# Maxima over keys taken by VectorE from both score banks through turned 32x32 blocks

**Profiler page.** One profiled execution on the slowest core, in us unless ns is written; L12 is line 12 of the kernel. 1 busy time (PEld: TensorE's weight loads), 2 busy tenths in 40 slices (PEclk: granted clock), 3 DMA queues, 4 the chain that ended last, 5 costly groups with the idle time before them and its releaser, 6 DMA issues.

```text
span 431.2 us, 24610 instructions
## 1 busy us (share of the span) xinstructions
PE 394.2 (91%) x10334; PEld 329.1 (76%) x10334; DVE 387.9 (90%) x690; ACT 379.8 (88%) x751; POOL 333.3 (77%) x410
## 2 busy tenths in 40 slices
PE   0899999787999999999999999999999989998975
PEld 0355555676888888888889888888888888887765
DVE  5988988677899899999999999999999989999896
ACT  2798898388999999999999999999999999998830
POOL 8668768438686888888898989888888878887670
PEclk9999999899999999999999999999999999999999
DMA  6665745933312425526262426252443523453597
GB/s 138 169 195 141 112 95 135 204 94 89 69 36 67 77 61 90 105 44 110 43 120 52 91 52 91 65 78 63 83 84 61 102 42 72 76 99 68 103 227 202
DMA packets 154070, 42.09 MB, mean 98 GB/s; under 512 B 117824, under 2 KB 151144, under 8 KB 153832
## 3 DMA queue, kind: packets, MB, share of 16 engines
q1 hardware_dynamic: 142736, 37.89, 43.2%
q10 hardware_dynamic: 11224, 2.62, 3.0%
HBM read 21.09 MB, written 16.27 MB: 87 GB/s over the span
## 4 chain that ended last, share of the span: by engine, by line
PE 68%; DVE 4%; SPq 4%; issue 3%; ACT 1%; DMA 1%; POOL 1%; DVEq 0%; ACTq 0%; POOLq 0%
PE ps_s L1093 13%; PE ps_s L1208 13%; PE ps_s L1088 12%; PE ps_o L1110 12%; PE ps_t L1199 10%; PE ps_r L1136 7%; SPq L226 3%; DVE mx L1319 1%; SPq L208 1%; DVE mcol L1363 1%; PE ps_s L1183 1%; DMA y_dram<-big 1%; ACT big L1283 1%; POOL big L945 1%; DVE xr L1405 1%
## 5 line engine op out<-in xcount | busy, mean ns | idle before, releaser
L945 POOL TENSOR_TENSOR big<-p,big 128x512 f16<-128x512 f32 x128 | 148.2, 1158 | 53.3 <-ACT big L1283 50.2
L1363 DVE TENSOR_REDUCE mcol<-ps_t 128x4 bf16<-128x512 bf16 x128 | 87.9, 687 | 18.5 <-PE ps_t L1199 17.1
L1093 PE MATMUL ps_s<-by_q_room,e 96*128 96x64 f16 x2048 | 103.5, 192 | 0.9 <-issue 0.9
L1088 PE MATMUL ps_s<-qbd,kst 96*128 96x128 f16 x1024 | 99.6, 219 | 2.9 <-PEq L319 2.5
L1239 ACT ACTIVATE xr<-ps_s 128x512 bf16<-128x512 f32 x128 | 83.0, 649 | 13.3 <-PE ps_s L1093 12.7
L1323 DVE TENSOR_TENSOR big<-ps_y,big 128x512 f16<-128x512 f32 x128 | 88.2, 689 | 3.8 <-ACT big L1283 2.7
L1319 DVE TENSOR_TENSOR mx<-xr,ps_s 128x512 bf16<-128x512 bf16 x128 | 86.7, 678 | 1.2 <-ACT xr L1239 1.1
L1093 PEld LDWEIGHTS ps_s<-by_q_room,e 96*128 96x128 f16 x2048 | 85.5, 97 | 1.3 <-issue 1.3
L1283 ACT ACTIVATE big<-ps_y 128x512 f16<-128x512 f32 x128 | 83.1, 649 | 2.5 <-DMA y_dram<-big 2.4
L292 POOL COPY by_q_room<-qrel 96x256 uint32<-96x256 uint32 x128 | 78.4, 629 | 8.0 <-DMA qrel<-qr_dram 4.9
L1261 ACT ACTIVATE ps_y<-ps_s 128x512 f32<-128x512 f32 x128 | 82.1, 642 | 1.9 <-DVE big L1323 1.7
(11 more groups left out here) (135 smaller groups left out, 498.0 us busy)
## 6 DMA issues: line engine op xcount, KB each, us to landing
rel_dram<-xr SPq DMA_DIRECT2D x30, 256.0 KB, 2.5
xr<-rel_dram SPq DMA_DIRECT2D x60, 128.0 KB, 3.7
kst<-big SPq DMA_DIRECT2D x48, 64.0 KB, 2.0
qrel<-qr_dram SPq DMA_DIRECT2D x192, 16.0 KB
qbd<-q_dram SPq DMA_DIRECT2D x192, 16.0 KB
y_dram<-big SPq DMA_DIRECT2D x4, 512.0 KB, 3.8
big<-y_dram SPq DMA_DIRECT2D x4, 512.0 KB, 6.6
attT<-relv_dram SPq DMA_DIRECT2D x1, 1536.0 KB, 6.5
```

The lines of the kernel that those rows point to most:

```text
L945: nc.gpsimd.tensor_tensor(probs[:, k // 8, 1, 1, k % 8, :], p32[:, k % 2, 1, :], probs[:, k // 8, 0, 1, k % 8, :], ALU.subtract).then_inc( ...
L1088: nc.tensor.matmul(bank[:, P * g:P * g + P], kst[:, g, S * k + P * kh:S * k + P * kh + P], rhs, start=(g == 0), stop=False, skip_group_che ...
L1093: ins = nc.tensor.matmul(bank.rearrange("p (h q j) -> p h q j", q=Q0, j=J)[:, :, q, :], e4[:, first:first + P], rhs.rearrange("p (h j) -> ...
L1363: nc.vector.tensor_reduce(mcol[:, k % 2, :], ps_tb, X_AXIS, ALU.max).then_inc(mcol_ready, 1)
```

**Starting point.**

| what | value |
|---|---|
| median of 3 runs | 433.1 us |
| the profiled execution | 431.2 us of span |
| TensorE busy | 394.2 us, 91% |
| VectorE busy | 387.9 us, 90%, 690 instructions |
| ScalarE busy | 379.8 us, 88%, 751 instructions |
| GpSimd busy | 333.3 us, 77% |
| chain that ended last | TensorE 68%, VectorE 4% |
| from 200 to 300 us, busy | TensorE 97.83 us, VectorE 96.66 us, ScalarE 98.40 us, GpSimd 85.92 us |

**Computes.**

```python
content  = einsum('bhqd,bhkd->bhqk', q, k)
relative = einsum('bhqd,qkd->bhqk', q, rel_k[idx])
scores = (content + relative) / sqrt(8)
w = softmax(scores, axis=-1)
out = einsum('bhqk,bhkd->bhqd', w, v) + einsum('bhqk,qkd->bhqd', w, rel_v[idx])
...
x = x + out @ Wo.T + bo + ffn(xn)
```

**Change tried.** The copy on ScalarE, the elementwise maximum, and the four transposes go. VectorE runs a maximum reduction on each of the two score banks itself, with the input turned in blocks of 32x32: for every block of 32 keys (one of the four partition groups) and 32 columns, the result stands with the column on the partition, 128x16 for a bank. TensorE then brings the four partition groups together in one bank of 128x128 fp32: a first matmul fills it with a mask (0 for the values that belong to a row, -3e38 for the others), and four matmuls, each with a weight tile that copies one group of 32 partitions to all four, add the maxima. VectorE reduces that bank of 128 columns to 4 numbers. The eight matmuls that subtract them stay. The mask and the weight tiles are built once in the first stage.

```diff
@@ -44,6 +44,8 @@
 ESTART = EW - S
 PAD = S - 1 - M
 NU = 2 * S - P
+WAYS = 4
+FAR = -3.0e38
 LN_EPS = 1e-5
 Q_EPS = 1e-5
 SCALE = 1.0 / math.sqrt(HD)
...
@@ -163,8 +165,10 @@
         shift = sb("shift", [P, 2, CH], F32)
         neghalf = sb("neghalf", [P, 2 * CH], F32)
 
-        mx = sb("mx", [P, COLS], BF16)
-        mcol = sb("mcol", [P, 2, G], BF16)
+        route = sb("route", [P, 4, P], BF16)
+        fence = sb("fence", [P, COLS // 32, KH, 4], BF16)
+        tops = sb("tops", [P, 2, KH, COLS // 32], BF16)
+        mcol = sb("mcol", [P, 2, COLS // 32 // WAYS], BF16)
         own = sb("own", [P, 4, D], F32)
 
         obd_flat = own[:, :, :].rearrange("p s n -> p (s n)")
...
@@ -552,6 +557,12 @@
             nc.gpsimd.memset(v["qbd"][:, :, :, :, :].rearrange("p s g h c -> p (s g h c)").bitcast(F32), 0.0).then_inc(zero_q, 1)
             nc.gpsimd.memset(v["qrel"][:, :, :, :].rearrange("p h j c -> p (h j c)").bitcast(F32), 0.0).then_inc(zero_q, 1)
             inverse_deviation(0)
+            nc.gpsimd.memset(v["fence"][:, :, :, :].rearrange("p j k a -> p (j k a)"), FAR).then_inc(fence_ready, 1)
+            pool.wait_ge(fence_ready, 1)
+            for r in range(4):
+                own = v["fence"][32 * r:32 * r + 32, :, :, :].rearrange("p (g w) k a -> p w g (k a)", w=WAYS)
+                nc.gpsimd.memset(own[:, r % WAYS, :, :], 0.0).then_inc(fence_ready, 1)
+            pool.wait_ge(fence_ready, 5)
             nc.gpsimd.memset(pick[0:64, :], 0.0).then_inc(pick_zero, 1)
             pool.wait_ge(pick_zero, 1)
             for row in (0, 32):
...
@@ -721,6 +732,9 @@
                     dve.wait_ge(ident_ready, 1)
                     nc.vector.tensor_copy(identb[:, :], identf[:, :])
                     nc.vector.tensor_scalar(negid[:, :], identf[:, :], -1.0, None, ALU.mult)
+                    for a in range(4):
+                        nc.vector.tensor_copy(v["route"][:, a, :].rearrange("p (r c) -> p r c", c=32),
+                                              identf[:, 32 * a:32 * a + 32].rearrange("p (o c) -> p o c", o=1).to_broadcast([P, 4, 32]))
                     nc.vector.tensor_reduce(hmask[:, :], identf[:, :].rearrange("p (q h) -> p h q", h=HH), X_AXIS, ALU.add)
                 if c == 0:
                     dve.wait_ge(pad_in, 32)
...
@@ -844,7 +860,7 @@
     banks = ((ps_s[:, 0, 0, :], ps_s[:, 0, 1, :]), (ps_s[:, 1, 0, :], ps_s[:, 1, 1, :]), (ps_s[:, 0, 0, :], ps_s[:, 0, 1, :]), (ps_t[:, :], ps_o[:, :]))
     OUT_ORDER = (0, 1, 3, 2)
     identf = v["identf"]
-    inv = s0[:, 0:4 * H].bitcast(F32)
+    inv = v["inv_room"][:, 0:2 * H]
     out_t = out.rearrange("b (h p) d -> h p b d", p=P)
     ALL = NQB * UNITS
 
...
@@ -972,12 +988,11 @@
                         pool.wait_ge(qrel_in, (su + 1) * (16 * NDMA))
                         pool.wait_ge(scores_ready, 8 * (su - 1) + 2 * x + 2)
 
-                        pool.wait_ge(maxT_ready, n + 1)
+                        pool.wait_ge(routed, n + 1)
                         half_pair(nc, v, x, half)
                     if unit(qb, k - 1):
 
                         if n + 1 < ALL:
-                            pool.wait_ge(half_copied, n + 2)
                             pool.wait_ge(scores_ready, n + 2)
                         low_part(*unit(qb, k - 1))
                     for steps, stage in (((25, 25), add_high), ((27, 27), add_low), ((29, 33), normalize)):
...
@@ -1095,6 +1110,15 @@
                                                start=False, stop=(q == Q0 - 1), skip_group_check=True)
                     ins.then_inc((half_ready, scores_ready)[kh], 1)
 
+            def spread_maxima(k):
+
+                nc.tensor.matmul(ps_m, identb[:, :], fence[:, :, :, :].rearrange("p j k a -> p (j k a)"),
+                                 start=True, stop=False, skip_group_check=True)
+                for a in range(4):
+                    ins = nc.tensor.matmul(ps_m.rearrange("p (j k a) -> p k j a", k=KH, a=4)[:, :, :, a], route[:, a, :],
+                                           tops[:, k % 2, :, :], start=False, stop=(a == 3), skip_group_check=True)
+                ins.then_inc(routed, 1)
+
             def pv(qb, k):
 
                 n = UNITS * qb + k
...
@@ -1193,11 +1217,9 @@
                     if n == 2:
                         down_part(nc, v, ps_r[:, :], (2, 3), None)
                         add_bias(nc, v, ps_r[:, :], 0).then_inc(rest_ready, 1)
-                    pe.wait_ge(max_ready, n + 1)
+                    pe.wait_ge(tops_ready, n + 1)
                     wait(pe, mcol_ready, n)
-                    for g in range(G):
-                        ins = nc.tensor.transpose(ps_tb[:, g, :], mx[:, P * g:P * g + P], identb[:, :])
-                    ins.then_inc(maxT_ready, 1)
+                    spread_maxima(k)
                     if k < UNITS - 1:
                         scores(qb, k + 1)
                     elif not last:
...
@@ -1230,14 +1252,6 @@
 
         @block.scalar
         def _(act):
-            def copy_half(qb, k):
-
-                n = UNITS * qb + k
-                act.wait_ge(half_ready, n + 1)
-
-                wait(act, max_ready, n)
-                nc.scalar.activation(s0[:, :], ps_s[:, k % 2, 0, :], ACT.Copy).then_inc(half_copied, 1)
-
             def move_relative(qb, bg, half):
 
                 done = 2 * (BG * qb + bg) + half + 1
...
@@ -1289,10 +1303,6 @@
                         exponentials(*unit(qb, k - 1))
                     if unit(qb, k - 1):
                         high_part(*unit(qb, k - 1), 0)
-                    if k < UNITS - 1:
-                        copy_half(qb, k + 1)
-                    elif not last:
-                        copy_half(qb + 1, 0)
                     rel = relative_of(qb, k, 13)
                     if rel:
                         move_relative(*rel)
...
@@ -1314,9 +1323,11 @@
             def maximum(qb, k):
 
                 n = UNITS * qb + k
-                dve.wait_ge(half_copied, n + 1)
-                dve.wait_ge(scores_ready, n + 1)
-                nc.vector.tensor_tensor(mx[:, :], s0[:, :], ps_s[:, k % 2, 1, :], ALU.max).then_inc(max_ready, 1)
+                for kh in range(KH):
+                    dve.wait_ge((half_ready, scores_ready)[kh], n + 1)
+                    ins = nc.vector.tensor_reduce(tops[:, k % 2, kh, :], ps_s[:, k % 2, kh, :].rearrange("p (j c) -> p j c", c=32),
+                                                  X_AXIS, ALU.max, apply_transpose=True)
+                ins.then_inc(tops_ready, 1)
 
             def low_part(qb, k):
                 dve.wait_ge(hi0_ready, UNITS * qb + k + 1)
...
@@ -1357,10 +1368,10 @@
                 for k in range(UNITS):
                     n = UNITS * qb + k
 
-                    dve.wait_ge(maxT_ready, n + 1)
+                    dve.wait_ge(routed, n + 1)
 
                     wait(dve, shifted, n - 1)
-                    nc.vector.tensor_reduce(mcol[:, k % 2, :], ps_tb, X_AXIS, ALU.max).then_inc(mcol_ready, 1)
+                    nc.vector.tensor_reduce(mcol[:, k % 2, :], ps_m.rearrange("p (g n) -> p g n", n=8 * WAYS), X_AXIS, ALU.max).then_inc(mcol_ready, 1)
                     if qb == 0 and k == 2:
 
                         dve.wait_ge(rest_ready, 1)
```

More of the change, by code:

```diff
@@ L145, in layer_kernel @@
         wo_sb = in_xr(D)
-        s0 = in_xr(COLS, BF16)
+        inv_room = in_xr(COLS // 2)
         place[0] = 0
@@ L337, in build_first @@
         hhi_ready, hlo_ready, xhi_ready, xlo_ready = sem("hhi_ready"), (sem("hlo_ready0"), sem("hlo_ready1")), sem("xhi_ready"), sem("xlo_ready")
+        fence_ready = sem("fence_ready")
         bias_ready, e_hi_ready, gv_hi_ready = sem("bias_ready"), sem("e_hi_ready"), sem("gv_hi_ready")
@@ L825, in build_main @@
     kst, e4, qbd, qrel, qrel_by_q, v_sb, gv, probs = v["kst"], v["e4"], v["qbd"], v["qrel"], v["qrel_by_q"], v["v_sb"], v["gv"], v["probs"]
-    s0, p32, rT, land, rrden, wo_sb = v["s0"], v["p32"], v["rT"], v["land"], v["rrden"], v["wo_sb"]
-    attT, mx, mcol, rel_dram = v["attT"], v["mx"], v["mcol"], v["rel_dram"]
+    p32, rT, land, rrden, wo_sb = v["p32"], v["rT"], v["land"], v["rrden"], v["wo_sb"]
+    attT, mcol, rel_dram = v["attT"], v["mcol"], v["rel_dram"]
+    route, fence, tops = v["route"], v["fence"], v["tops"]
     own, hmask = v["own"], v["hmask"]
@@ L830, in build_main @@
     ps_s, ps_o, ps_r, ps_y = v["ps_s"], v["ps_o"], v["ps_r"], v["ps_y"]
-    ps_tb = v["ps_t"][:, 0:COLS // 2].bitcast(BF16).rearrange("p (g n) -> p g n", g=G)
+    FIELDS = COLS // 32 * KH * 4
+    ps_m = v["ps_t"][:, 0:FIELDS]
     PIECE = 8 * QN // 4
@@ L858, in build_main @@
         rest_ready, rest_added = sem("rest_ready"), sem("rest_added")
-        half_ready, half_copied = sem("half_ready"), sem("half_copied")
-        scores_ready, max_ready, maxT_ready = sem("scores_ready"), sem("max_ready"), sem("maxT_ready")
+        half_ready, scores_ready = sem("half_ready"), sem("scores_ready")
+        tops_ready, routed = sem("tops_ready"), sem("routed")
```

(1 more changed line is left out.)

**Forecast.** The prediction took VectorE to bound the main loop: 128 units at 1.06 us each, 136 us more than the 433 us before, less some 9 us in the first units, gave 560 us; range 440 to 580, holding both cases.

**Effect.** New time over old: 1.0234, so slower.

The changed kernel takes 440.5 us (median of 3 runs, 439.45 to 443.33) against 433.1 us before: the ratio is 1.0234, with a 95% interval from 1.0141 to 1.0327. It is slower by 2.3%, and 120 us faster than the 560 us that were predicted. The profiled execution has a span of 437.6 us, 6.4 us more than that of before.

What follows compares the result with a forecast made beforehand.

Steps and rivals of the forecast that it cites:

- the small reduction: Main loop, VectorE: the new reduction of 128 columns costs about 0.22 us, judged by the 0.23 us of a 128-wide copy.
- The 2.6 us: VectorE's need per main-loop unit if turning is free: 0.17 us more work on 2.42 us busy now.
- The way to a faster kernel that it named: Main loop: two turning passes cost only 0.50 us each, VectorE needs 2.4 us, TensorE sets the pace: 426 us; faster 0.07.
- the relief of ScalarE: Main loop: 128 copy passes leave ScalarE, each occupying it about 0.5 us, so it stops being a limit.
- if the fused reduction pays that too: Main loop, VectorE: each turning reduction costs 1.08 us, like the plain turn without overlap; 0.96 us more a unit; held likelier.
- the 9 us taken back for the first units: First units of the main loop: some 9 us less added time, because VectorE has no reciprocals there yet.
- the stride of the read: Doubt about the 1.18 us plain turn as a price for turning reductions: that row also reads with a stride.
- The cheap case: Main loop: a turning pass costs a plain one's 0.60 us; a unit is 0.1 us over the present period: +13 us, 446 us.

**Why the prediction was wrong.**

**The kernel became slower because VectorE, whose load grew, is now the engine that sets the pace.** Each unit of the loop has two full-width maximum passes on VectorE where it had one (1.23 us instead of 0.60), and the reduction after it shrank from 0.61 to 0.21 us, so that VectorE has 0.23 us more to do. It is busy 99.6% in the middle of the loop, where the profile lists no wait of it in 200 us while TensorE waits 0.17 us a unit for its maxima, and the median distance of two units went from 2.48 to 2.57 us. With the maxima of the second bank taken over half the columns, and nothing else eased, the distance fell to 2.45 us and the kernel to 427.5 us, 13 us under the changed kernel and below the one of before.

**The direction and the bottleneck were right, one sum partly by luck.** The prediction said that ScalarE would stop being a limit and VectorE become the one, that with turning at no cost VectorE would need about 2.6 us a unit, and that the small reduction would take 0.22 us; measured are 2.57 and 0.21 us. The 2.6 us came from two errors that offset each other: VectorE got 0.23 us more work a unit and not 0.17, and this was added to 2.42 us of busy time where the work itself was about 2.57 - 0.23 = 2.34 us. The way to a faster kernel that it named, two turning passes at 0.50 us each, didn't come: by their starts they take 0.61 us each. It gave the relief of ScalarE no value of its own, and that was right: with a fifth pass, whose output nobody reads, given back to ScalarE in every unit (busy 99.7% instead of 81%) the kernel took 441.7 us, against 440.5 us.

**The step that failed: "if the fused reduction pays that too".** The prediction took the 1.18 us of the one plain 32x32 turn in the trace (1.08 us without the overlap) as the likelier price of a turning reduction, 0.96 us more a unit and 123 us in all. That term, less the 9 us taken back for the first units, is 114 of the 120 us between the 560 us that were predicted and the measured 440.5 us; the latter stands at the very edge of the stated range of 440 to 580 us. The turning reduction takes 687 ns. The same two reductions without the turn take 679 ns, and the kernel with them 442.25 us. The plain turn was slow for a reason of its own: its output was scattered with strides. With straight rows on the output it takes 0.72 and 0.70 us, even when it still reads with a stride of 16 elements. The prediction had named the stride of the read as its doubt, and chose the wrong side of it; the write it had not looked at. The Trainium skill, page "Vector Engine (DVE) Microarchitecture Reference", section "3.8 The reshape front-end and per-opcode configuration", has the 32x32 transposition "Pipelined to sustain one element per cycle per lane". By that rule the turn is free in a reduction, and the runs agree (687 against 679 ns); the plain turn with the scattered output took longer (1.17 us) than the one with straight rows (0.72 us). The Trainium skill, page "VectorE: DVE Perf Modes", section "The three transpose paths", says that such a turn gives separate 32x32 blocks and never a full 128x128 one. This kernel agrees in its shape: it needs the mask matmul and four joining matmuls a unit to bring the partition groups together.

**The cheap case was mis-sized too.** For a free turn the prediction had 446 us, 13 us more than before; measured are 7.4 us more. It multiplied the ordinary unit of 2.49 us by 128. But in the kernel of before the mean unit was 2.58 us against a median of 2.48: some units are 0.3 to 2.5 us longer, 13 us in all. After the change that excess is 6 us. The medians alone would have cost 11.4 us; the loop grew by 4.2 us.

**Where the gain of ScalarE's relief went.** In the kernel of before ScalarE did set the ordinary unit: its five passes follow one another there without a gap, and with half of its copy left out the median distance was 2.41 us instead of 2.48, and the kernel took 429.1 us against 432.4 us on the same chip. The next limit stands right behind; by its busy time of over 98% from 200 to 300 us in the two kernels that reached it (2.41 and 2.45 us a unit) it is TensorE, which is read from the traces and not shown by a run. So even a removal that cost VectorE nothing would have had little to win here, and the 0.23 us that went to VectorE overran it.

**What to carry to other kernels.**

When three engines are each over 96% busy, take a pass off one of them only if no other gets it: count the sum of start-to-start distances on the receiving engine, and compare it with the present distance of two units, here 2.55 to 2.60 against 2.48 us. Before the duration of one instruction is carried over to another, compare the access patterns on both sides, the output first; a slow row may be slow for its layout and not for its operation. Multiply by the mean distance of the units, not by that of a tidy stretch of the timeline.

**What the runs showed of the hardware.**

- A maximum reduction that turns 32x32 blocks of 128x512 fp32 from PSUM on the way takes 687 ns, the plain one 679 ns.
- A plain 32x32 turn of 128x512 fp32 from PSUM to SBUF takes 0.70 to 0.72 us with straight rows on the output and 1.08 to 1.17 us when the output is scattered (neighbouring elements 16 bytes apart, in runs of 8); a stride of 64 bytes on the read costs nothing (0.70 against 0.72 us). Which feature of the scattered pattern costs the time is not shown.
- TensorE's stalls in which it waits for nothing that the profile shows ("issue") come to 5.6 us between 200 and 400 us before the change and to 0.2 us after it. With the second bank's maxima halved, where TensorE is full again, they are 3.1 us; with the fifth ScalarE pass put back, where it is not, 0.2 us. They go with a TensorE that has no waiting time in each unit (after the change about 0.17 us). Why they vanish where TensorE waits, and what a stall is, stays open.
